# Layer 1 of a four-layer convolution kernel: clips on ScalarE, GpSimd's passes a phase later, one image load per pair, a buffer for each round

**Trace summary.** One profiled execution on the slowest core, in us unless ns is written; L12 is line 12 of the kernel. 1 busy time (PEld: TensorE's weight loads), 2 busy tenths in 40 slices (PEclk: granted clock), 3 DMA queues, 4 the chain that ended last, 5 costly groups with the idle time before them and its releaser, 6 DMA issues. The chain is left out here.

```text
span 5523.1 us, 78027 instructions
## 1 busy us (share of the span) xinstructions
PE 4260.3 (77%) x28232; PEld 1661.1 (30%) x28232; DVE 3744.2 (68%) x3299; ACT 2063.9 (37%) x1594; POOL 3067.9 (56%) x1380
## 2 busy tenths in 40 slices
PE   2789956777767699463798888898789889999870
PEld 0233312222222488342222222232222222222220
DVE  8262448484848321684598888898759888889872
ACT  0111143444444244000454444545344445454432
POOL 1000036272726111784587877888658788888870
PEclk9899978888888899786899999999889999999985
DMA  1050331414140455565587888888778788888779
GB/s 71 1 183 1 116 66 31 93 26 99 19 105 1 123 152 148 179 216 178 134 210 194 207 204 197 201 204 202 187 173 207 191 201 204 200 204 202 195 183 354
DMA packets 336522, 836.87 MB, mean 152 GB/s; under 512 B 94856, under 2 KB 127880, under 8 KB 322824
## 3 DMA queue, kind: packets, MB, share of 16 engines
q1 hardware_dynamic: 271240, 672.59, 48.2%
q10 hardware_dynamic: 48256, 92.85, 6.1%
q0 software_dynamic: 16640, 67.12, 4.3%
HBM read 658.17 MB, written 131.60 MB: 143 GB/s over the span
## 5 line engine op out<-in xcount | busy, mean ns | idle before, releaser
L1389 POOL TENSOR_TENSOR arena<-arena 128x1024 f32<-128x1024 f32 x864 | 1904.5, 2231 | 510.5 <-DVEq L1491 389.1
L157 PE MATMUL psum<-arena 64*64 64x512 f32 x11520 | 1312.4, 614 | 540.6 <-ACTq L815 190.3
L1565 ACT ACTIVATE arena<-arena 128x3072 f32 (+1 forms) x288 | 798.1, 2771 | 1225.9 <-PE psum L1688 1020.8
L1688 PE MATMUL psum<-arena 64*64 64x512 f32 x9216 | 1146.6, 623 | 105.1 <-POOL arena L1389 98.0
L1481 DVE COPY_PREDICATED arena<-psum,arena 128x3072 f32<-128x3072 uint8 x288 | 1067.1, 3705 | 0.0
L157 PEld LDWEIGHTS psum<-arena 64*64 64x64 f32 x11520 | 459.1, 138 | 1393.0 <-issue 1034.8
L1488 DVE COPY_PREDICATED arena<-psum,arena 128x2048 f32<-128x2048 uint8 x288 | 723.1, 2511 | 110.9 <-issue 90.3
L1662 PE MATMUL psum<-arena 128*109 (+1 forms) x1152 | 568.7, 626 | 91.0 <-ACT arena L1637 83.8
L1669 PE MATMUL psum<-arena 36*128 36x512 f32 x1152 | 596.6, 639 | 44.3 <-POOLq L1379 22.3
L1688 PEld LDWEIGHTS psum<-arena 64*64 64x64 f32 x9216 | 323.2, 137 | 896.8 <-issue 895.6
L1521 DVE TENSOR_TENSOR arena<-arena,psum 128x1024 f32<-128x1024 f32 x288 | 351.5, 1220 | 37.3 <-PE psum L1669 4.4
(11 more groups left out here) (147 smaller groups left out, 4121.0 us busy)
## 6 DMA issues: line engine op xcount, KB each, us to landing
arena<-corners SPq DMA_DIRECT2D x3456, 128.0 KB, 3.8
arena<-x SPq DMA_DIRECT2D x48, 1024.0 KB, 15.8
x<-arena ACTq DMA_DIRECT2D x128, 256.0 KB, 4.2
hartley<-arena POOLq DMA_DIRECT2D x64, 512.0 KB, 4.5
arena<-hartley SPq DMA_DIRECT2D x32, 1024.0 KB, 7.8
arena<-arena ACTq DMA_DIRECT2D x192, 144.0 KB
arena<-in_x SPq DMA_DIRECT2D x8, 2048.0 KB, 9.2
arena<-in_x SPq DMA_DIRECT2D x32, 512.0 KB, 4.0
```

The lines of the kernel that those rows point to most:

```text
L157: last = nc.tensor.matmul(out(i, j), weights(i, j, t), source(i, j, t // 3, t % 3), start=(t == 0), stop=(t == K - 1), tile_position=(i * ...
L1389: nc.gpsimd.tensor_tensor(d[:, q], d[:, q], tap[:, m], ALU.mult).then_inc(prod, 1)
L1565: nc.scalar.activation(Dv[:, s, XYP:UP + 1, :, 0:W], shifted(1, ((PW, 3), (PW, RO), (1, W))), ACT.Identity)
L1688: last = nc.tensor.matmul(mixed[e * HP:(e + 1) * HP, p], wd[rows, k], Dv[rows, k % 3, q, e * (RO // 2):(e + 1) * (RO // 2), 0:W], start=st ...
```

**Timings so far.**

| what | value |
|---|---|
| median of three runs | 5517.88 us |
| the profiled execution's own time | 5525.14 us |
| its span | 5523.1 us |
| granted TensorE clock, mean | 0.89 |
| busy share: PE, DVE, ACT, POOL | 77%, 68%, 37%, 56% |
| tiles of layer 1 (L692's drain, 32 of them) | first 782.2 us, last 1787.2 us |

**Computes.**

```python
xn  = instance_norm(x1)                        # per (sample, channel) plane
off = conv3x3(xn, w_off)                       # 32 -> 64 channels: a row and a column offset for each pixel
rows, cols = clip(off + grid, 0, 127)
r0, r1, c0, c1 = floor(rows), ceil(rows), floor(cols), ceil(cols)
fr, fc = rows - r0, cols - c0
t = fr * (xn[r1, c0] - xn[r0, c0]) + xn[r0, c0]
b = fr * (xn[r1, c1] - xn[r0, c1]) + xn[r0, c1]
mapped = fc * (b - t) + t
x2 = conv3x3(mapped, w_conv) + b_conv + x1
```

**Patch.**

- The clips of the offsets at the image's border go from VectorE (finish) to ScalarE (end of evict), each as Relu; an upper clip is Relu of the negated value, negated again.
- Of GpSimd's six passes a tile, the three on `line` go to VectorE (start of down). The other three stay and wait for the previous tile's down.
- A pair's image is loaded and normalized into one half of the partitions only, and GpSimd copies it to the other half.
- Each of the eight rounds has a buffer of its own: two in y and six in D, which is free after the tiles. xin has two buffers, and the first two x1 reads of a pair are issued before its tiles.

```diff
--- before.py
+++ after.py
@@ -37,7 +37,7 @@
 RO = CH // W
 STEPS = HW // CH
 PARTS = 4
-ARENA = 52400
+ARENA = 52700
 
 
 def flat(x):
@@ -523,11 +523,12 @@
     ORIGIN = MPN + PW + 1
     D = carve(3 * 3 * CH).rearrange("p (s n h w) -> p s n h w", s=3, n=3, w=W)
     ACROSS_X, ACROSS_Y, CORNER = range(3)
+    later = D.rearrange("p s n h w -> p (s n) (h w)")
     spare = carve(CH).rearrange("p (h w) -> p h w", w=W)
     maps = carve(3 * 2 * CH).rearrange("p (s m f) -> p s m f", s=3, m=2)
     ROW, COL = range(2)
     y = carve(2 * CH).rearrange("p (s f) -> p s f", s=2)
-    xin = carve(CH)
+    xin = carve(2 * CH).rearrange("p (s f) -> p s f", s=2)
     woff = carve(K * 2 * HP).rearrange("p (t j o) -> p t j o", t=K, j=2)
     wconv = carve(K * HP).rearrange("p (t o) -> p t o", t=K)
     index = carve(2 * NIDX).rearrange("p (n i) -> p n i", n=2)
@@ -552,22 +553,33 @@
     above = [positive[:, n].bitcast(I32).rearrange("p (h w) -> p h w", w=W) for n in range(2)]
     with ExitStack() as held:
         imgs = [held.enter_context(nc.semaphore(f"l1_img{c}")) for c in range(PARTS)]
-        (scaled, wts, zeroed, normed, conved, evicted, offsets_in, clipped, ext_out, far_ready, signed, sized, copied, picked,
-         u_ready, tile_done, y_in, added, summed, std_in, std_ready, xread, st0, st1) = (
+        (scaled, wts, zeroed, once, normed, conved, evicted, offsets_in, ext_out, far_ready, signed, sized, copied, picked,
+         u_ready, tile_done, y_in, added, summed, std_in, std_ready, xin0, xin1, st0, st1) = (
             held.enter_context(nc.semaphore("l1_" + n)) for n in (
-                "scaled", "wts", "zero", "norm", "conv", "evicted", "offs", "clip", "ext", "far", "signed", "sized", "copied",
-                "picked", "u", "tile", "y", "added", "sum", "stdin", "std", "xin", "st0", "st1"))
+                "scaled", "wts", "zero", "once", "norm", "conv", "evicted", "offs", "ext", "far", "signed", "sized", "copied",
+                "picked", "u", "tile", "y", "added", "sum", "stdin", "std", "x0", "x1", "st0", "st1"))
         block = held.enter_context(nc.Block())
-        ST = (st0, st1)
+        XIN, ST = (xin0, xin1), (st0, st1)
         N_WTS = 16 * (3 * NB + NB + 1)
+
+        def first(c):
+
+            return slice(c % 2 * HP, (c % 2 + 1) * HP)
+
+        def second(c):
+
+            return slice((1 - c % 2) * HP, (2 - c % 2) * HP)
+
+        def rounds_buffer(q):
+
+            return y[:, q] if q < 2 else later[:, q - 2]
 
         @block.sync
         def _(sp):
             def load_image(p):
                 rows = x1p[p].rearrange("p (h w) -> p h w", w=W)
                 for c in range(PARTS):
-                    for j in range(2):
-                        sp.dma_start(part_rows(inner[j * HP:(j + 1) * HP], c), part_rows(rows, c)).then_inc(imgs[c], 16)
+                    sp.dma_start(part_rows(inner[first(c)], c), part_rows(rows, c)).then_inc(imgs[c], 16)
 
             load_image(0)
             sp.wait_ge(zeroed, 1)
@@ -582,6 +594,19 @@
 
         @block.gpsimd
         def _(pool):
+            def fetch(p, q):
+                m = p * TILES + q
+                if m > 1:
+                    pool.wait_ge(added, m - 1)
+                for k in range(2):
+                    pool.dma_start(xin[k * HP:(k + 1) * HP, q % 2].rearrange("p (j f) -> p j f", j=2),
+                                   x1r[p, k][:, MIX[q]]).then_inc(XIN[q % 2], 16)
+
+            def repeat(p, c):
+
+                pool.wait_ge(once, p * PARTS + c + 1)
+                nc.gpsimd.tensor_copy(part_rows(inner[second(c)], c), part_rows(inner[first(c)], c)).then_inc(normed, 1)
+
             nc.gpsimd.memset(woff, 0.0)
             nc.gpsimd.memset(wconv, 0.0)
             nc.gpsimd.memset(none, 0.0)
@@ -591,30 +616,29 @@
             nc.gpsimd.memset(MP, 0.0)
             nc.gpsimd.memset(XT, 0.0)
             pool.drain().then_inc(zeroed, 1)
+            for c in range(PARTS):
+                repeat(0, c)
             for p in range(PAIRS):
+                for q in range(2):
+                    fetch(p, q)
                 for t in range(TILES):
                     n, s = p * TILES + t, t % 3
                     size_x = maps[:, s, COL].rearrange("p (h w) -> p h w", w=W)
-                    here = XT[:, s, 1:1 + RO, 1:1 + W]
-                    corner, across, line = D[:, s, CORNER], D[:, s, ACROSS_Y], D[:, s, ACROSS_X]
+                    corner, across = D[:, s, CORNER], D[:, s, ACROSS_Y]
                     pool.wait_ge(picked, n + 1)
+                    if t:
+                        pool.wait_ge(tile_done, n)
                     nc.gpsimd.tensor_tensor(corner, corner, across, ALU.subtract)
-                    nc.gpsimd.tensor_tensor(line, line, here, ALU.subtract)
                     pool.drain()
                     pool.wait_ge(sized, n + 1)
                     nc.gpsimd.tensor_tensor(corner, corner, size_x, ALU.mult)
-                    nc.gpsimd.tensor_tensor(line, line, size_x, ALU.mult)
                     pool.drain()
                     nc.gpsimd.tensor_tensor(corner, corner, across, ALU.add)
-                    nc.gpsimd.tensor_tensor(line, line, here, ALU.add)
                     pool.drain().then_inc(u_ready, 1)
-                for q, r in enumerate(MIX):
-                    m = p * TILES + q
-                    if m:
-                        pool.wait_ge(added, m)
-                    for k in range(2):
-                        pool.dma_start(xin[k * HP:(k + 1) * HP].rearrange("p (j f) -> p j f", j=2),
-                                       x1r[p, k][:, r]).then_inc(xread, 16)
+                for q in range(2, TILES):
+                    fetch(p, q)
+                    if p + 1 < PAIRS and 3 <= q < 3 + PARTS:
+                        repeat(p + 1, q - 3)
 
         @block.vector
         def _(dve):
@@ -634,15 +658,7 @@
             def finish(p, t):
 
                 s = t % 3
-                ty, tx = views(s)
                 dve.wait_ge(offsets_in, p * TILES + (t + 1))
-                nc.vector.tensor_scalar(tx[:, :, 0:1], tx[:, :, 0:1], 0.0, None, ALU.max)
-                nc.vector.tensor_scalar(tx[:, :, W - 1:W], tx[:, :, W - 1:W], 0.0, None, ALU.min)
-                if t == 0:
-                    nc.vector.tensor_scalar(ty[0:HP, 0:1], ty[0:HP, 0:1], 0.0, None, ALU.max)
-                if t == LAST:
-                    nc.vector.tensor_scalar(ty[HP:P, RO - 1:RO], ty[HP:P, RO - 1:RO], 0.0, None, ALU.min)
-                dve.drain().then_inc(clipped, 1)
                 nc.vector.tensor_reduce(ext, maps[:, s].rearrange("p m f -> p (m f)"), AX.X, ALU.max,
                                         apply_absolute_value=True).then_inc(ext_out, 1)
 
@@ -695,6 +711,14 @@
 
                 s = t % 3
                 line, other = D[:, s, ACROSS_X], D[:, s, CORNER]
+                here = XT[:, s, 1:1 + RO, 1:1 + W]
+                dve.wait_ge(sized, p * TILES + (t + 1))
+                nc.vector.tensor_tensor(line, line, here, ALU.subtract)
+                dve.drain()
+                nc.vector.tensor_tensor(line, line, views(s)[1], ALU.mult)
+                dve.drain()
+                nc.vector.tensor_tensor(line, line, here, ALU.add)
+                dve.drain()
                 dve.wait_ge(u_ready, p * TILES + (t + 1))
                 nc.vector.tensor_tensor(other, other, line, ALU.subtract)
                 dve.drain()
@@ -729,10 +753,10 @@
                         down(p, t - 1)
                 down(p, LAST)
                 for q in range(TILES):
-                    out = y[:, q % 2]
+                    out = rounds_buffer(q)
                     dve.wait_ge(y_in, p * TILES + (q + 1))
-                    dve.wait_ge(xread, p * (32 * TILES) + 32 * (q + 1))
-                    nc.vector.tensor_tensor(out, out, xin, ALU.add)
+                    dve.wait_ge(XIN[q % 2], p * (16 * TILES) + 32 * (q // 2 + 1))
+                    nc.vector.tensor_tensor(out, out, xin[:, q % 2], ALU.add)
                     dve.drain().then_inc(added, 1)
                     for j in range(2):
                         nc.vector.bn_stats(halves[:, bass.ds(p * ENTRIES + (2 * q + j) * 6, 6)], out[:, j * BANK:(j + 1) * BANK])
@@ -750,9 +774,10 @@
             act.wait_ge(scaled, 1)
 
             def normalize(p, c):
-                act.wait_ge(imgs[c], 32 * (p + 1))
-                nc.scalar.activation(part_rows(inner, c), part_rows(inner, c), ACT.Identity, bias=twin[:, p, 1:2],
-                                     scale=twin[:, p, 0:1]).then_inc(normed, 1)
+                act.wait_ge(imgs[c], 16 * (p + 1))
+                rows = part_rows(inner[first(c)], c)
+                nc.scalar.activation(rows, rows, ACT.Identity, bias=twin[first(c), p, 1:2],
+                                     scale=twin[first(c), p, 0:1]).then_inc(once, 1)
 
             def evict(p, t):
                 for r in range(ROUNDS):
@@ -763,6 +788,17 @@
```

(32 more changed lines are left out.)

**Estimate beforehand.** VectorE was taken to pace the tiles, its waits for x1 reads the rounds. Tiles 120 us plus boundaries, last pair and start 135 us sum to 255 us, less some contention: 5275 us, range 5225 to 5340.

**Effect.** Faster: a run takes 3.9% less time than it did.

The changed kernel took 5294.05 us (median of four runs, 5292.01 to 5303.35), beside 5515.02 us for the kernel before in the same comparison: ratio 0.9607, 95% interval 0.9586 to 0.9627, which is 221 us less.

A forecast was written before the change was run, and what follows sets the result against it.

The forecast's parts named there:

- contention: Between pairs: GpSimd's repeat contends with VectorE's adds; some unspecified amount taken off the 255 us sum.
- 22.8 to 18.2 us a tile: Layer 1 tiles: VectorE's period from one clip to the next falls to 18.2 us, 4.6 us less.
- a pass of VectorE costs 3.3 us beside GpSimd: Tile, down: three passes cost about 3.3 us each while GpSimd runs beside them, 1.23 us when it doesn't.
- 2.6 us a tile to the clips: Tile: VectorE loses 2.6 us of clips, which go to ScalarE at about 1 us more, within its slack.
- the exchange of the line passes: Tile, down: VectorE loses 9.9 us of slow passes and gains six at 1.3 us with their gap, 7.9 us.
- Tile term 120 us: Layer 1's tile stages: 4.6 us less a tile, less at a pair's ends, about 30 us a pair, 120 in all.
- Boundary term 33 us each: Between pairs: half the image load, early reads and no store wait save about 33 us at each of three boundaries.
- VectorE's adds wait for their x1 reads: Rounds stage: adds wait up to 11.3 us at a time, 154 us in three pairs, reads sharing DMA with doubled load.
- The way from the last tile to the next pair's second offset round: Between pairs: about 85 us falls to six rounds at TensorE's 7.8 us, 47 us, plus some 5 to start.
- Last pair 20 us: Rounds after the last pair's tiles: perhaps 20 us saved.
- Start 15 us: Layer 1's start: 15 us saved.
- The strongest way to the other side: ScalarE's clips and waits before tile 0, and GpSimd's repeats holding up reads, take back all gain: about 5530 us.

**Why the prediction was right in its total, and where its terms were off.**

The forecast was 5275 us, 5225 to 5340; the measured time is 5294 us. Of the 222 us gained, 95 come from GpSimd's later start in a tile and some 90 from loading the image once and giving each round its own buffer, taken together. The terms of the forecast add up to 255 us, some 33 us too many: three came out 14, 12 and 15 us lower and one 9 us higher. A further 12 us taken off for contention, with no row behind them, brought the total to within some 20 us, which is in part luck.

- **Main cause, tile stage: GpSimd's passes collided with VectorE's, and now start after down.** With only the wait for the previous down taken out, the kernel took 5389.1 us instead of 5294.1: 95 us of the 106 us that the four tile stages gained. Forecast was 22.8 to 18.2 us a tile; the trace has 18.2, and 22.2 without the wait. That a pass of VectorE costs 3.3 us beside GpSimd and 1.23 us without it was right in the forecast.
- **A wrong reason inside that right number.** The forecast charged 2.6 us a tile to the clips and counted their move, and it counted the exchange of the line passes. With the clips put back on VectorE the kernel took 5301.0 us and the strip 0.18 us instead of 2.31; with all six passes on GpSimd, a phase later, it took 5291.5 us. Undone one at a time, neither move is worth anything here. The missing 2.1 us of the strip were the same collision, booked to the instruction that met it. The Trainium skill, page "SBUF — State Buffer", section "Who interferes with whom", says that a VectorE instruction with two SBUF inputs contends with a GpSimd instruction that reads SBUF, that a copy or tensor_scalar can do so in a 2-port mode, that the shared pair of ports is an exclusive lock, and that on trn2 tensor_reduce never contends. The rows agree: 1.23 against 3.23 us for the two-input pass, 0.18 against 2.31 us for the strip, and a reduce at 2.29 us with GpSimd beside it or not.
- **Tile term 120 us, measured 106 us.** The gain of the usual tile was multiplied too widely. A pair's first tile, 15 us to the next one's reduce in both kernels, gained nothing, and neither did its last tile, which still has VectorE and GpSimd in turns (29.8 us from its reduce to its end, 28.6 before). After:

```profile
1126.02 3.21 DVE L718 TENSOR_TENSOR arena<-arena 128x1024 f32<-128x1024 f32 x1
1129.30 3.20 DVE L720 TENSOR_TENSOR arena<-arena 128x1024 f32<-128x1024 f32 x1
1134.78 1.22 DVE L723 TENSOR_TENSOR arena<-arena 128x1024 f32<-128x1024 f32 x1 [2.28 <-POOLq L637]
```

- **Boundary term 33 us each, measured 29.** The forecast put first that VectorE's adds wait for their x1 reads, 154 us in three pairs; the row gives 116 of them to the reads and 37.5 to ScalarE's evictions. It named the doubled load and the store wait in the same breath, and did not see that these two are one cause. ScalarE waited with the third round's eviction for the first round's store, and the store crawled because the image load filled the DMA engines. With the doubled load alone back, a boundary is 1.3 us longer; with two buffers for the eight rounds alone back, 3.6 us; with both, 21 us (the kernel took 5326.2, 5303.1 and 5385.9 us). Of the 29 us, 21 belong to that pair of causes together. The other 8 us fit the x1 reads, now issued before the tiles: the first add comes 0.4 us after the last tile instead of 10.5. No run took these reads out, so this is not shown.
- **The way from the last tile to the next pair's second offset round: forecast 52 us, measured 55.** It was put at 5 us to start and six rounds of 7.8 us. The first of the six is the slow one: TensorE had stood still for 22 us, its granted clock was at 0.50, and the fifth round left 11.0 to 12.3 us behind the third, while later ones are 7.7 us apart. ScalarE's normalizing, which stands between the evictions, is not the reason: in the last pair, which has none, the same step is 11.3 us. ScalarE's third and fifth eviction there, and a window just behind the third:

```profile
1596.76 1.11 ACT L855 ACTIVATE arena<-psum,arena 128x1024 f32<-128x1024 f32 x1 [35.28 <-issue]
...
1608.04 1.11 ACT L855 ACTIVATE arena<-psum,arena 128x1024 f32<-128x1024 f32 x1 [7.30 <-PE psum L157]
```

```profile
1598.00:1603.00 5.00, 4.97 (x28) 1.58 (x32) 2.77 (x4) 1.11 (x1) 1.46 (x3) 0.61 0.98 307
```

- **Last pair 20 us, measured 5.** This step failed: the forecast gave the last rounds most of a boundary's gain, but no image load runs beside them, and there the third round had left 8.5 us after the last tile already, not 34.5.
- **Start 15 us, measured 24.** The forecast gave no working for this term. The weights stand behind the whole image load in SyncE's program, and SyncE came to them 24 us earlier; with the load doubled again the first tile came 28 us later.
- **Contention of GpSimd's repeats with the adds, put at some 12 us.** Three adds in the layer ran into a repeat and took 3.26, 3.69 and 2.98 us instead of 1.23, 6 us in all. No run shows whether any of it reached the total. VectorE, then GpSimd:

```profile
1149.41 3.69 DVE L759 TENSOR_TENSOR arena<-arena 128x1024 f32<-128x1024 f32 x1 [1.46 <-ACTq L857]
```

```profile
1148.42 3.60 POOL L608 COPY arena<-arena 64x4096 f32<-64x4096 f32 x1 [3.66 <-ACT arena L779]
```

- **The strongest way to the other side did not come.** It was that ScalarE's longer chain and GpSimd's repeats take the whole gain back. ScalarE's added clips are three instructions of 0.2 us in a usual tile, GpSimd's repeats took 3.6 us each, and the waits before a pair's first tile cost nothing that shows: VectorE's first reduce starts 1.0 us after the eviction of TensorE's second offset round, and ScalarE goes on 0.2 us after its clips.

**What to carry to other kernels.**

When a small instruction shows a long time, look which instruction of the neighbouring engine ended at that moment: moving the small one elsewhere may buy nothing, while shifting the neighbour by one phase buys all. When a stage waits for a transfer that shares its engines with a bulk load, either a free buffer or a smaller load can be enough, so undo them one at a time and together before crediting either. When a number of the sum comes out right, look whether its parts do. Price the last repetition of a stage from its own rows, as it may lack the load that slows the others.

**What the runs showed of the hardware that I had not expected.**

- **Turns, not slowing.** With both engines on two-input passes, a pass lasts as long as the rest of the other's plus its own: 2.2 + 1.1 us, seen as 3.2 us on both. Predicated copies (mask in PSUM) kept 1.3 us and the reduce 2.29 us beside GpSimd.
- **A pause of some 2.2 us before a pair's fourth and seventh tile**, in the kernels before and after, booked to issue ahead of near_tile's first instruction. After:

```profile
1035.45 0.15 DVE L701 COPY arena<-arena 128x1 f32<-128x1 f32 x1 [3.23 <-issue]
...
1053.70 0.15 DVE L701 COPY arena<-arena 128x1 f32<-128x1 f32 x1 [1.01 <-issue]
```

  It makes those tiles 20.5 us instead of 18.2. With the clips back on VectorE there is none. With six passes on GpSimd only the one before the fourth tile is left, and it is hidden by the wait for GpSimd. Beside each pause the trace has a transfer of 8 KB on the instruction queue q14 that starts 1.8 to 2.1 us before the pause ends; the window from 1033.0 to 1034.5 us holds this one and no other:

```profile
q14 instruction: 1, 0.01, 1.7%
```

  The kernel without the pauses has no such transfer ahead of these instructions. That VectorE waits for its unrolled program to be fetched fits this; no run tested it.
- **A store of 512 KB (two of 256 KB) was out 4.2 us after its issue beside the last of the single load, and 21.4 us beside the doubled one.** In the last pair of the kernel with two buffers, with no image load beside it, it took 3.6 us.
- **A standstill costs TensorE more than its length.** After 22 us without matmuls the next round ran at a granted clock of 0.50 to 0.61 at first and took 10 to 11 us instead of 7.7.
